# Decoder layer on eight cores: projections in another order, and identity products on TensorE around the first transposes

**Profiler page.** How to read it: one execution, slowest core, us unless ns; L and a number is a source line. 1 busy time by engine, 2 the same in 40 slices (tenths; PEclk the granted TensorE clock), 3 DMA queues, 4 the chain that set the end, 5 groups by cost and what they waited for, 6 DMA issues and landing times.

```text
span 735.5 us, 11868 instructions; the slowest of 8 cores (729.0 to 735.5 us)
## 1 busy us (share of the span) xinstructions
PE 601.2 (82%) x3684; PEld 404.9 (55%) x3688; DVE 486.7 (66%) x1377; ACT 323.9 (44%) x816; POOL 326.6 (44%) x883
## 2 busy tenths in 40 slices
PE   3999877877887887888888759785776897899997
PEld 0433457766776776777777743363553445463333
DVE  4699276888888888887888965347695155660102
ACT  1666523555445555553555414325524751621111
POOL 5022175788777777886777730050070701000000
PEclk9999978999999999999999969998689999888888
DMA  3112300000000000000000005062000002730700
GB/s 90 50 60 78 127 1 1 1 2 0 2 1 1 3 1 2 0 2 1 2 1 1 2 1 200 1 193 72 1 0 8 5 2 75 243 133 6 251 1 8
DMA packets 12638, 30.02 MB, mean 41 GB/s; under 512 B 2544, under 2 KB 9328, under 8 KB 10272
## 3 DMA queue, kind: packets, MB, share of 16 engines
q1 hardware_dynamic: 12576, 29.26, 12.2%
HBM read 29.13 MB, written 0.13 MB: 40 GB/s over the span
## 4 chain that ended last, share of the span: by engine, by line
PE 51%; DVE 29%; ACT 11%; issue 6%; POOL 2%; DMA 0%; DVEq 0%; SPq 0%; POOLq 0%; ACTq 0%
PE PS L1548 5%; PE PS L1169 5%; PE PS L1140 4%; DVE scratch L1655 4%; PE PS L1179 4%; DVE PS L1683 4%; DVE scratch L1907 3%; PE PS L1436 3%; ACT scratch L798 2%; PE PS L1527 2%; PE PS L1261 2%; PE PS L1106 2%; PE PS L1066 2%; PE PS L1151 2%; PE PS L1127 2%
## 5 line engine op out<-in xcount | busy, mean ns | idle before, releaser
L1140 PE MATMUL PS<-scratch 128*128 128x72 f32 x252 | 42.3, 292 | 35.6 <-ACT scratch L798 35.6
L1117 PE MATMUL PS<-scratch 128*128 128x128 f32 x512 | 66.1, 278 | 2.4 <-DVE scratch L1674 1.6
L1117 PEld LDWEIGHTS PS<-scratch 128*128 128x128 f32 x512 | 63.1, 194 | 4.5 <-issue 1.7
L1066 PE MATMUL PS<-xT,scratch 128*128 128x512 f32 x128 | 60.0, 615 | 4.0 <-ACT betaT L741 2.1
L1140 PEld LDWEIGHTS PS<-scratch 128*128 128x128 f32 x252 | 34.7, 200 | 49.3 <-issue 49.3
L1683 DVE TENSOR_TENSOR PS<-scratch,PS 128x96 f32<-128x96 f32 (+1 forms) x192 | 52.5, 273 | 11.8 <-POOL scratch L605 0.7
L1655 DVE SCALAR_TENSOR_TENSOR scratch<-PS,cw,scratch 128x511 f32<-128x511 f32 (+2 forms) x72 | 48.4, 741 | 13.5 <-ACT scratch L761 13.2
L1671 DVE TENSOR_TENSOR scratch<-PS,scratch 128x512 f32<-128x512 f32 x64 | 43.7, 682 | 17.8 <-issue 17.7
L798 ACT ACTIVATE scratch<-PS 128x256 f32<-128x256 f32 x63 | 24.1, 383 | 64.4 <-PE PS L1151 63.9
L1151 PE MATMUL PS<-ident,scratch 128*128 128x128 f32 x126 | 26.7, 294 | 28.7 <-DVE scratch L1735 28.7
L1066 PEld LDWEIGHTS PS<-xT,scratch 128*128 128x128 f32 x128 | 24.0, 195 | 38.1 <-issue 29.3
(11 more groups left out here) (281 smaller groups left out, 1574.9 us busy)
## 6 DMA issues: line engine op xcount, KB each, us to landing
scratch<-w_gate_up SPq DMA_DIRECT2D x10, 1024.0 KB, 9.7
scratch<-w_qkva SPq DMA_DIRECT2D x32, 128.0 KB, 2.0
kept<-w_gate_up SPq DMA_DIRECT2D x4, 1024.0 KB, 6.4
scratch<-w_down SPq DMA_DIRECT2D x10, 128.0 KB, 8.0
kept<-w_o SPq DMA_DIRECT2D x1, 1024.0 KB, 9.1
kept<-slots SPq DMA_DIRECT2D x1, 1024.0 KB, 6.4
KQ<-w_gate_up SPq DMA_DIRECT2D x1, 1024.0 KB, 6.1
VO<-w_gate_up SPq DMA_DIRECT2D x1, 1024.0 KB, 6.2
```

What stands on the lines that cost most here:

```text
L1066: ins = nc.tensor.matmul(PS[:, bank, :], wh[:, u % RING, k, :], xT[:, k, :], start=(k == 0), stop=(k == KT - 1))
L1117: ins = nc.tensor.matmul(PS[:, DOT_FIRST[m % 2], :].rearrange("p (a t s) -> p a t s", t=C, s=HALF)[:, :, :, s], pick[:, s, :], own_block[: ...
L1140: ins = nc.tensor.matmul(eff[:, :, HG * g:HG * (g + 1)], WT[:, o % 2, g], GM[:, o % 2, g, :, :, c0:c0 + C + 1], start=True, stop=True)
```

**Starting point.**

| what | value |
|---|---|
| median of 3 runs | 726.23 us (725.38 to 729.86) |
| profiled execution, span of its slowest core | 735.5 us (cores 729.0 to 735.5) |
| PE busy / DVE / ACT / POOL | 601.2 / 486.7 / 323.9 / 326.6 us |
| chain that ended last, by engine | PE 51%, DVE 29%, ACT 11%, issue 6%, POOL 2% |
| granted TensorE clock, 0 to 88 us | 1.00 |
| granted TensorE clock, 98 to 103, 103 to 108, 118 to 123 us | 0.70, 0.50, 0.50 |

**Task.**

```python
x = x + attn(layernorm(x))          # H = 8 heads, DK = DV = 128, D = 256, K = 4
# in attn, L = 512 tokens:
q = silu(dconv(x @ Wq, cqw, cqb)); k = silu(dconv(x @ Wk, ckw, ckb)) * DK ** -0.5
v = silu(dconv(x @ Wv, cvw, cvb))   # dconv: causal, 4 taps, for each channel
a = sigmoid(x @ Wa + ba)            # decay, 1024 channels
beta = sigmoid(x @ Wb + bb)         # one for each head
def step(S, ins):                   # scanned over the tokens
    err = einsum('bhvk,bhk->bhv', S, kt) - vt
    Sn = at[..., None] * S - bt[..., None, None] * err[..., None] * kt[:, :, None, :]
    return Sn, einsum('bhvk,bhk->bhv', Sn, qt)
o = layernorm(o) * ln_g + ln_b;  return (o * sigmoid(x @ Wg)) @ Wo
```

**Change tried.** The order of the units becomes k, q, v within a head (`ORDER`), the decay units go between the units of q, k and v (`FRONT`), with a bank of their own (6), and beta is projected after the first two units into bank 7, without TensorE waiting for its sigmoid. ScalarE copies each decay unit with its bias, and takes the sigmoid by spans of 64 tokens: the first ahead of unit 18, the other seven inside the recurrence (`SIGMOIDS`). The first chunk's decay products move from VectorE to GpSimd. ScalarE runs one-column activations into `unread` (Sqrt, Sigmoid, Silu) ahead of the first use of each function. The first two own grams and the first chunk's later grams go to bank 6 (`EARLY_GRAMS`). The scratch mark of the projections is raised ahead of `GS`. TensorE multiplies `ident` by itself into bank 0, 14 times before the transposes and twice after each of the four; bank 0 is overwritten by the first unit.

```diff
--- before.py
+++ after.py
@@ -64,6 +64,18 @@
 BQ = 4 * QUAD
 
 
+ORDER = (1, 0, 2)
+FRONT = [("unit", 0), ("unit", 1), ("beta", 0), ("decay", 0)] + [
+    item for h in range(1, H) for item in (("unit", 2 * h), ("unit", 2 * h + 1), ("decay", h))] + [
+    ("unit", u) for u in range(2 * H, 3 * H)]
+WEIGHTED = [item for item in FRONT if item[0] != "beta"]
+SPREADS = {3: (0,), 4: (1,)} | {3 * h + 1: (h,) for h in range(2, H)}
+DECAY_BANK, BETA_BANK, EARLY_GRAMS = 6, 7, 6
+SPAN = 2 * CH
+SIGMOID_AT, TABLES_AFTER = 18, 6
+SIGMOIDS = {0: 1, 1: 2, 5: 3, 9: 4, 13: 5, 17: 6, 21: 7}
+
+
 
 def wait(eng, sem, value):
     if isinstance(value, int) and value <= 0:
...
@@ -163,8 +176,8 @@
         ST = cut(NP * P).rearrange("p (n k) -> p n k", n=NP)
         KBT = cut(NP * P).rearrange("p (n k) -> p n k", n=NP)
         GM = cut(2 * GN * 2 * HG * REACH).rearrange("p (u g y h t) -> p u g y h t", u=2, g=GN, y=2, h=HG)
+        at[0] = max(at[0], projections_end)
         GS = cut(2 * 2 * NP * 2 * C).rearrange("p (u y j t) -> p u y j t", u=2, y=2, j=2 * NP)
-        at[0] = max(at[0], projections_end)
         pick = cut(C * P).rearrange("p (s c) -> p s c", s=C)
         DEC = cut(2 * NP * NB * BQ).rearrange("p (u n b c) -> p u n b c", u=2, n=NP, b=NB)
         PREF = cut(NP * NB * C)
...
@@ -480,10 +493,12 @@
 
             sp.dma_start(cw[:, :, :], conv_pack).then_inc(small_loaded, 16)
 
-            for u in range(H + 3 * H):
-                wait(sp, qkv_projected, min(u - RING + 1, 3 * H))
-                wait(sp, decay_projected, u - RING + 1 - 3 * H)
-                sp.dma_start(wh[:, u % RING], w_qkva[u]).then_inc(weights_loaded[u % RING], 16)
+            for at_, (kind, u) in enumerate(WEIGHTED):
+                if at_ >= RING:
+                    before, done = WEIGHTED[at_ - RING]
+                    wait(sp, qkv_projected if before == "unit" else decay_projected, done + 1)
+                sp.dma_start(wh[:, at_ % RING], w_qkva[u // 3 * 3 + ORDER[u % 3] if kind == "unit" else 3 * H + u]
+                             ).then_inc(weights_loaded[at_ % RING], 16)
 
 
             sp.dma_start(wg_early, w_gate[:, 0:2]).then_inc(gate_weights_loaded, 16)
@@ -638,8 +653,12 @@
 
             pool.wait_ge(decay_ones_ready, 2 * HALF)
             for h in range(H):
+                if h == TABLES_AFTER:
+                    pool.wait_ge(decay_ready, 1)
+                    work_out_decays(nc.gpsimd, me, 0, 0)
+                    work_out_decays(nc.gpsimd, me, 0, 1)
                 pool.wait_ge(beta_spread_kept, h + 1)
-                pool.wait_ge(silu_ready, 3 * h + 2)
+                pool.wait_ge(silu_ready, 3 * h + 1)
                 part = KB[:, h // HG, :, h % HG]
                 nc.gpsimd.tensor_tensor(out=part, in0=part, in1=KQ[:, 0, h, 0:L], op=ALU.mult).then_inc(beta_keys_ready, 1)
             pool.wait_ge(pickers_ready, 1)
@@ -647,6 +666,7 @@
             own_gram(0)
             own_gram(1)
             inverse(0)
+            pool.wait_ge(silu_ready, 3 * H)
             for m in range(NBLK):
                 o, i = m // NB, m % NB
                 if i > 0 and m < NBLK - 1:
@@ -660,6 +680,7 @@
                     if i == 0:
                         wait(pool, decayed_dots_ready, NB * o)
                         wait(pool, decay_ends_kept, o)
+                        wait(pool, decay_ready, (o + 1) // 2 + 1)
                         work_out_decays(nc.gpsimd, me, o + 1, 0)
                     if i == 1:
                         work_out_decays(nc.gpsimd, me, o + 1, 1)
@@ -733,49 +754,50 @@
         @block.scalar
         def _(act):
 
-            act.wait_ge(constants_ready, 9)
+            act.wait_ge(constants_ready, 4)
+            nc.scalar.activation(unread[:, 0:1], eps_col[:, 0:1], ACT.Sqrt)
             act.wait_ge(moments_ready, NT)
             nc.scalar.activation(std[:, 0:NT], mv[:, 0:NT, 1], ACT.Sqrt, bias=eps_col[:, 0:1]).then_inc(std_ready, 1)
+            nc.scalar.activation(unread[:, 1:2], eps_col[:, 0:1], ACT.Sigmoid)
+            act.wait_ge(constants_ready, 9)
             act.wait_ge(small_loaded, 64)
-            act.wait_ge(beta_projected, 1)
-            nc.scalar.activation(betaT[:, :, :], PS[0:H, 0:B, :], ACT.Sigmoid, bias=bb_sb[:, 0:1]).then_inc(beta_sigmoid_ready, 1)
-            act.wait_ge(beta_sigmoid_ready, 1)
-            nc.scalar.mul(betaT[:, :, :], betaT[:, :, :], S2).then_inc(beta_ready, 1)
-
-
+
+            def beta_sigmoid():
+                act.wait_ge(beta_projected, 1)
+                nc.scalar.activation(betaT[:, :, :], PS[0:H, BETA_BANK:BETA_BANK + B, :], ACT.Sigmoid,
+                                     bias=bb_sb[:, 0:1]).then_inc(beta_sigmoid_ready, 1)
+                nc.scalar.activation(unread[:, 2:3], eps_col[:, 0:1], ACT.Silu)
+                act.wait_ge(beta_sigmoid_ready, 1)
+                nc.scalar.mul(betaT[:, :, :], betaT[:, :, :], S2).then_inc(beta_ready, 1)
+
+            def keep_decay(h):
+
+                act.wait_ge(decay_projected, h + 1)
+                nc.scalar.activation(A[:, h], PS[:, DECAY_BANK, :], ACT.Identity, bias=cw[:, h, 15:16]).then_inc(decay_copied, 1)
+
+            def decay_sigmoid(part):
+                act.wait_ge(decay_copied, H)
+                tokens = A[:, :, part * SPAN:(part + 1) * SPAN]
+                nc.scalar.activation(tokens, tokens, ACT.Sigmoid).then_inc(decay_ready, 1)
 
             def activate(u):
-                n, q = u // 3, u % 3
+                n, q = u // 3, ORDER[u % 3]
                 dst = (KQ[:, 1, n, 1:L + 1], KQ[:, 0, n, 0:L], VO[:, n])[q]
                 act.wait_ge(conv_ready, u + 1)
                 nc.scalar.activation(dst, acc[:, u % 4], ACT.Silu).then_inc(silu_ready, 1)
 
-            for u in range(3 * H + 2):
-                h, q = u // 3, u % 3
-                if q == 0 and h > 0:
-                    act.wait_ge(beta_spread, h)
-                    nc.scalar.activation(KB[:, (h - 1) // HG, :, (h - 1) % HG], PS[:, 7, :], ACT.Copy).then_inc(beta_spread_kept, 1)
-                if h < H:
-                    act.wait_ge(qkv_projected, u + 1)
-                    wait(act, silu_ready, u - 3)
-                    nc.scalar.activation(acc[:, u % 4, :], PS[:, u % 6, :], ACT.Identity,
-                                         scale=cw[:, h, 5 * q + 3:5 * q + 4],
-                                         bias=cw[:, h, 5 * q + 4:5 * q + 5]).then_inc(conv_started, 1)
-                if u >= 2:
-                    activate(u - 2)
-
-
...
@@ -824,24 +846,34 @@
                 nc.scalar.activation(W[:, o % 2].rearrange("p g s h -> p g (s h)"),
                                      ident[:, :].unsqueeze(1).to_broadcast([P, GN, P]), ACT.Copy, scale=0.0).then_inc(errors_cleared, 1)
 
-            def decay_units(first, end):
-                for h in range(first, end):
-                    act.wait_ge(decay_projected, h + 1)
-                    nc.scalar.activation(A[:, h], PS[:, A_BANKS[h % 3], :], ACT.Sigmoid, bias=cw[:, h, 15:16]).then_inc(decay_ready, 1)
-
-
-            decay_units(0, 3)
+            for u in range(3 * H + 1):
+                h, q = u // 3, ORDER[u % 3]
+                if u % 2 == 0 and 0 < u <= 2 * H:
+                    keep_decay(u // 2 - 1)
+                if u == SIGMOID_AT:
+                    decay_sigmoid(0)
+                if u == 3 * H:
+                    decay_ends(0)
+                for n in SPREADS.get(u, ()):
+                    act.wait_ge(beta_spread, n + 1)
+                    nc.scalar.activation(KB[:, n // HG, :, n % HG], PS[:, BETA_BANK, :], ACT.Copy).then_inc(beta_spread_kept, 1)
+                if h < H:
+                    act.wait_ge(qkv_projected, u + 1)
+                    wait(act, silu_ready, u - 3)
+                    nc.scalar.activation(acc[:, u % 4, :], PS[:, u % 6, :], ACT.Identity,
+                                         scale=cw[:, h, 5 * q + 3:5 * q + 4],
+                                         bias=cw[:, h, 5 * q + 4:5 * q + 5]).then_inc(conv_started, 1)
+                if u == 1:
+                    beta_sigmoid()
+                if u >= 2:
+                    activate(u - 2)
+
             own_gram(0)
-            decay_units(3, 4)
             own_gram(1)
-            decay_units(4, 5)
+            activate(3 * H - 1)
             act.wait_ge(pickers_ready, 1)
             later_gram(0, 0)
-            decay_units(5, 6)
             later_gram(0, 1)
-            decay_units(6, H)
-            act.wait_ge(decay_ready, H)
-            decay_ends(0)
 
             for m in range(NBLK - 1):
                 o, i = m // NB, m % NB
@@ -882,6 +914,8 @@
                 if i == 2 and o + 1 < NCH:
                     decay_ends(o + 1)
                 errors_turned(m)
+                if m in SIGMOIDS:
+                    decay_sigmoid(SIGMOIDS[m])
 
             def gate(h):
                 act.wait_ge(gate_projected, h + 1)
@@ -1040,9 +1074,15 @@
 
         @block.tensor
         def _(pe):
```

(104 more changed lines are left out.)

**After the run.** Slower: a run takes 0.88% more time than it did.

The changed kernel took 735.48 us (median of 6 runs, 730.73 to 736.34); the kernel before took 728.14 us beside it (6 runs, 725.38 to 729.86). The ratio is put at 1.0088, with a 95% interval of 1.0065 to 1.0111 (it is estimated from all the runs, and the quotient of the two medians is 1.010): slower, where faster had been forecast. Executions in which the four cores of one die ran clearly behind the others at a lower clock are left out of the times and ratios given here.

What follows compares the result with a forecast made beforehand. The recurrence waits for the front, whose new limit is TensorE (to about 77 us). First solve 6.8 us earlier, less 1 to 2 us given back, nets about 5: 726.2 - 5 = 721 us, range 715 to 727.

Steps and rivals of the forecast that it cites:

- Projections start 7 us earlier, at the quick pace: Start of the front: projections begin at about 11.4 us instead of 18.4, matmuls at 0.45 us rather than 0.9 from the outset.
- TensorE through with the projections at 77, VectorE's last convolution at 81 to 82: Middle of the front: TensorE limits it until about 77 us; VectorE's last eight units, 3 x 0.745 us each, end at 81 to 82.
- the forecast's own terms, 11.4 and 65: Front: projections start at about 11.4 us; 32 units x 1.71 us, beta 1.7 and eight spreads of 1.05 make 65 us.
- its two table loads as a risk: Front, ScalarE: the sigmoid amid the Silus, with two table loads, might hold ScalarE up; part of the 728 us slower case.
- From there to the first solve of the recurrence, 7.5 us: End of the front: grams, masks, dots and inverse take about 7.5 us after the convolutions, giving the first solve at 89.5.
- such a fall of the clock: Before the recurrence: TensorE, lightly loaded between 78 and 90 us, may be granted a lower clock sooner; no size given.
- 6.8 were forecast: Whole front: first solve of the recurrence at 89.5 us, 6.8 us earlier than in the kernel before.
- 1 to 2 us given back: Recurrence: seven sigmoids moved onto ScalarE, in every block's chain, with a table load early on, cost 1 to 2 us.
- The strongest way to the other side: Sigmoid amid Silus and later ones hold ScalarE up, lower clock stretches first blocks: 728 us; slower by over 1% had 0.05.

**Why the prediction was wrong.**

The forecast was 721 us, 5 less than the 726.2 of the kernel before; measured were 735.5 against 728.1 beside it, ratio 1.0088.

**The main cause.** The change moves seven sigmoids of the decays (0.62 us each) into the recurrence, on ScalarE right behind its copy of the turned errors and ahead of its scaling of the gram products. TensorE's next gram waits for the bank that this scaling reads. It started 0.6 us later. Where nothing else followed, such a block took 5.4 us for 5.0; in some of these blocks the granted TensorE clock fell to half right behind the late gram, and the block took 7.0 us. Between the first and the last of the 64 blocks one core went from 341.6 to 347.1 us, and the slowest one from 344.4 to 352.8. With the same seven sigmoids one instruction earlier, where ScalarE waits for TensorE anyway, the ratio to the kernel before was 0.9998 (0.9982 to 1.0014) and the held blocks were back at 5.0 us; with all seven ahead of the recurrence it was 0.9992 (0.997 to 1.0014); and the old kernel with its decay sigmoids taken this way, and nothing else changed, was at 1.0204.

**Projections start 7 us earlier, at the quick pace: nearly right.** They began at 11.97 us for 18.37, which is 6.4 us, with 0.46 us for a matmul. Without the identity products the first eight took 5.43 us for 3.70 and the recurrence started 3 to 4 us later; the whole kernel had a ratio of 1.0202, so these products are worth more than the pace of those eight.

**TensorE through with the projections at 77, VectorE's last convolution at 81 to 82: too early.** It was 79.2 and 85.35 us. TensorE's 2.2 us are one part: it began 0.6 us later than forecast and needed 67.2 us for the 65 (the forecast's own terms, 11.4 and 65, make 76.4 and not 77). The other part is that the sum left ScalarE out, though the text named its two table loads as a risk. They were 1.28 us each, with the sigmoid 3.2 us between Silus, in the stretch where VectorE needs a unit of ScalarE every 2.2 us; it waited 2.6 us. With a line in place of the sigmoid, and so no table load, the convolutions ended 1.7 us earlier. The Trainium skill, "ScalarE: Activation LUTs", section "What ACT_TABLE_LOAD costs", puts a switch at about 2.66 us: a load of about 1.28 us and a drain of about 1.38 us. The trace agrees on the load and shows no drain on either side of it: the Silu before ends at 67.70, the load runs from 67.72 to 69.00, and the sigmoid starts at 69.02, so a switch costs 1.3 us here.

**From there to the first solve of the recurrence, 7.5 us: mis-sized.** It took 9.8 us (85.35 to 95.12). The clock stood at 0.61 between 80 and 90 us on one core, and TensorE had nothing to do for 6.3 us of that stretch. The prediction had named such a fall of the clock and given it no price. Keeping TensorE busy in the gap raised the clock there to 0.90 and brought the recurrence forward by 1.0 us, and nothing after it: ratio 1.0101. The rest of the 2.3 us isn't traced. In all the front gave 1.2 us where 6.8 were forecast.

**"1 to 2 us given back" in the recurrence: the step that failed.** The forecast let the seven sigmoids take back 1 to 2 us of the gain of the front, because ScalarE is in the chain of every block, and showed no working for it. That is less than the seven sigmoids' own 4.3 us (7 x 0.62), and TensorE's wait behind them is not in it. On cores 4 to 7 the recurrence lost 3.3 to 8.4 us, and the time is that of the slowest of eight cores. What decides is who waits behind the added instruction. The bare holds make about 2.8 us (an estimate, 7 x 0.4); where a hold was followed by a fall of the clock the block lost 2.0 us, and on the slowest core further blocks behind it ran slow too (7.3 us for 6.0). The strongest way to the other side was named (ScalarE held up, a lower clock, 728 us): the right mechanism, but with the lower clock in the first blocks alone, where it came as late as block 22 of 64, and at 2 us over the kernel before, where 7 were measured.

The Trainium skill, "TensorE: Matmul & The Clock Gate", section "A second HAM failure mode: psum-queue depth-cycling", tells of a kernel whose clock swings between its two levels because TensorE idles for moments between groups of matmuls. The trace here agrees in that the granted clock went from 1.00 to 0.50 in the middle of a recurrence in which TensorE was busy for 35.0 of 44 us, in one place right behind a wait of 0.66 us ahead of the late gram. That such short waits set it off is an inference: the falls in the sigmoids' blocks were gone when the holds were gone, and falls at chunk starts are in every kernel here, the one before included.

**Open.** With the sigmoids out of the way the kernel is still only level with the old one, though its first solve comes about 1.2 us earlier. With all seven ahead of the recurrence, the work behind the recurrence took 278.7 to 279.4 us, against 276.8 to 277.3 us on four cores of the kernel before, and the granted clock 40 to 60 us into it was 0.86 to 0.92 for 1.00. Why the clock is lower there isn't shown. Nor was it tried which of the two orders of projections is better with the first span's sigmoid placed elsewhere.

**What to carry to other kernels.**

In a loop whose every step passes through an engine with idle time, that idle time is not free to use anywhere: put added work where the engine waits for another, not between a copy and the next copy that frees a buffer. Moving seven small instructions by one place each took the kernel from a ratio of 1.0088 to 0.9998, each to the kernel before on its own chip. And where the granted clock falls by itself now and then, price a hold by what may follow it (a block that lost 2.0 us) and not by its length alone (0.4 us), and take the slowest core.

**What the runs showed of the hardware that was not expected.**

- A gram of TensorE that started 0.6 us later than before was followed by a stretch of half clock, in which 8 matmuls of 128 columns took 2.08 us, where the same 8 took 1.16 at full clock. On core 5 of the kernel before such stretches came, past the first ten blocks, only where one chunk of four blocks ends and the next begins (whose first block then took 7.6 us for 6.0), and in the last blocks of the recurrence.
- Cores with the same program part ways: in one execution (with TensorE kept busy ahead of the recurrence) the recurrence took 346.9 us on one core and 358.5 on another.
- Identity products ahead of and between the transposes made the first eight projection matmuls take 3.70 us for 5.43.
- The granted clock can stand at 0.81 for 100 us and more: on cores 4 to 7 in the profiled execution of the kernel before the work behind the recurrence then took 292.2 to 293.0 us, where cores 0 to 3 took 276.8 to 277.3. So that span is 735.5 us, where the timed runs took 725 to 730.
